# Four fed steps in every unit of a selective scan, with two elementwise sums made by TensorE in PSUM

### What is the reference?

```python
def mamba_block(x, inproj, convw, convb, xproj, dtw, dtb, Alog, Dp, outw):
    xi, z = jnp.split(x @ inproj.T, 2, axis=-1)
    xc = ...                                   # causal convolution over time
    xi = jax.nn.silu((xc + convb[None, :, None]).transpose(0, 2, 1))
    dbc = xi @ xproj.T
    delta = jax.nn.softplus(dbc[..., :DTR] @ dtw.T + dtb)
    Bm = dbc[..., DTR:DTR + N]
    Cm = dbc[..., DTR + N:]
    A = -jnp.exp(Alog)
    dA = jnp.exp(delta[..., None] * A)
    bx = (delta * xi)[..., None] * Bm[:, :, None, :]
    def step(h, t):
        da, b_, c = t
        h = da * h + b_
        return (h, jnp.einsum('bdn,bn->bd', h, c))
    _, ys = lax.scan(step, h0, ...)            # over time
    y = ys.transpose(1, 0, 2) + Dp * xi
    return y * jax.nn.silu(z) @ outw.T
```

### Which lines change?

Steps 3, 7, 11 and 15 of each unit are fed (before: 3 and 7, and all four in the last unit only; the first unit had none and has 11 and 15 now). The sum of the step sizes' two parts is made by two accumulating matmuls into PSUM and copied by ScalarE. ScalarE writes the high part straight into the stack; the low part is made in PSUM as input minus high part and copied by ScalarE. The DMA moves into the stack are gone except in the first unit, and only rows 96 to 127 of the input are stored in DRAM. The input product on GpSimd stands behind step 9 instead of 7.

```diff
-FED, FED_LAST = (3, 7), (3, 7, 11, 15)
+FED, FED_LAST = (3, 7, 11, 15), (3, 7, 11, 15)
...
     if isinstance(unit[0], int) and unit == (0, 0):
-        return ()
+        return FED[2:]
...
         def pool_share(eng, ops, unit, s):
-            if s == 6:
-                eng.wait_ge(dt_log, w + 1)
-                eng.wait_ge(dl_stored, 16 * w)
-                ops.tensor_tensor(dl, dl, scr_c, ALU.add).then_inc(dt_made, 1)
-            if s == 7:
-                eng.wait_ge(dt_made, w + 1)
...
+            if s == 9:
+                eng.wait_ge(prep_read, prep_no(unit, K_DL, 1))
+                eng.wait_ge(uu_stored, 32 * w)
                 ops.tensor_tensor(uu, dl, xi[b], ALU.mult).then_inc(u_made, 1)
-            if s == 10:
-                eng.wait_ge(hi_made, w + 1)
...
-                ops.tensor_tensor(lo[:, :], uu, hi[:, :].bitcast(F32), ALU.subtract).then_inc(lo_made, 1)
...  SyncE, prepare
-                if s == 7:
-                    sp.wait_ge(dt_made, w + 1)
+                if s == 8:
+                    sp.wait_ge(prep_read, prep_no(unit, K_DL, 1))
                     sp.dma_start(dl_hbm[b], dl).then_inc(dl_stored, 16)
-                if s == 9:
+                if s == 11:
                     store_inputs(unit)
-                if s == 10:
-                    move(hi, hi_made, stack_moved, unit, 0)
-                if s == 12:
-                    move(lo, lo_made, stack_moved, unit, 1)
...
+                sp.dma_start(uu_hbm[b, FED_ROWS:P - 2 * GR], uu[FED_ROWS:P - 2 * GR, :]).then_inc(uu_stored, 16)
+                sp.wait_ge(dl_stored, 16 * w + 16)
+                sp.dma_start(uu_hbm[b, P - 2 * GR:P], uu[P - 2 * GR:P, :]).then_inc(uu_stored, 16)
...  ScalarE, prepare
+                if s in (7, 8):
+                    half = s - 7
+                    act.wait_ge(prep_mm, prep_no(unit, K_DL, half))
+                    nc.scalar.copy(dl[:, half * H:(half + 1) * H], (low_bank, p_bank)[half][:, :]).then_inc(prep_read, 1)
...
-                if s == 9:
+                if s == 10:
                     act.wait_ge(u_made, w + 1)
-                    act.wait_ge(stack_moved, 64 * w)
-                    act.wait_ge(lo_made, w)
-                    nc.scalar.copy(hi[:, :], uu).then_inc(hi_made, 1)
+                    for side in range(2):
+                        made = nc.scalar.copy(stack[b][0:D, side * T:(side + 1) * T], uu[side * D:(side + 1) * D, :])
+                    made.then_inc(hi_made, 1)
...
+                if s == 13:
+                    for half, src in enumerate(prep_bank):
+                        act.wait_ge(prep_mm, prep_no(unit, K_LO, half))
+                        for side in range(2):
+                            at = side * T + half * H
+                            kept = nc.scalar.copy(stack[b][D:2 * D, at:at + H], src[side * D:(side + 1) * D, :])
+                        kept.then_inc(prep_read, 1)
...  TensorE, prepare
+                if s in (6, 7):
+                    half = s - 6
+                    n, dst = prep_no(unit, K_DL, half), (low_bank, p_bank)[half]
+                    pe.wait_ge(dt_log, w + 1)
...
+                    nc.tensor.matmul(dst[:, :], ident, dl[:, half * H:(half + 1) * H], start=True, stop=False)
+                    nc.tensor.matmul(dst[:, :], ident, scr_c[:, half * H:(half + 1) * H], start=False, stop=True) \
+                        .then_inc(prep_mm, 1)
...
+                if s == 12:
+                    pe.wait_ge(hi_made, w + 1)
+                    for half, dst in enumerate(prep_bank):
+                        n = prep_no(unit, K_LO, half)
+                        pe.wait_ge(prep_read, n - 2)
+                        nc.tensor.matmul(dst[:, :], ident, uu[:, half * H:(half + 1) * H], start=True, stop=False)
+                        for side in range(2):
+                            at = side * T + half * H
+                            last = nc.tensor.matmul(dst[:, :], minus[:, D - side * D:3 * D - side * D],
+                                                    stack[b][0:D, at:at + H], start=False, stop=(side == 1))
+                        last.then_inc(prep_mm, 1)
...
+                if s == 13:
+                    pe.wait_ge(uu_stored, 32 * w + 32)
```

More of the change, by code:

```diff
@@ L67 @@
             14: (15, 16)}
-PER_BLOCK = 25
+PER_BLOCK = 33
 ARENA = 33000
@@ L79 @@
 DIRECT = 4
-FED, FED_LAST = (3, 7), (3, 7, 11, 15)
+FED, FED_LAST = (3, 7, 11, 15), (3, 7, 11, 15)
 DUMMIES = 6
 Q = H // 2
-K_XI, K_DT, K_DP, K_OUT, K_Z, K_MS, K_B, K_C = range(8)
+K_XI, K_DT, K_DP, K_OUT, K_DL, K_Z, K_MS, K_B, K_LO, K_C = range(10)
 YZ = 0
@@ L109, in fed_steps @@
     if isinstance(unit[0], int) and unit == (0, 0):
-        return ()
+        return FED[2:]
     return FED_LAST if isinstance(unit[0], int) and unit == (BLOCKS - 1, 1) else FED
 def fed_no(unit, s):
-    return 4 * unit[0] + (2 * unit[1] - 1 + fed_steps(unit).index(s))
+    return 8 * unit[0] + (4 * unit[1] - 1 + FED_LAST.index(s))
 def fed_turn(unit, s):
-    k = fed_steps(unit).index(s)
-    return k % 2, 2 * unit[0] + (unit[1] + k // 2)
+    k = FED_LAST.index(s)
+    if k % 2 == 0:
+        return 0, 4 * unit[0] + (2 * unit[1] + k // 2)
+    return 1, 4 * unit[0] + (2 * unit[1] + k // 2)
 def driven_no(unit, s):
@@ L129, in driven_no @@
         return done
-    return 2 * (STEPS - 2) * unit[0] + ((STEPS - 2) * unit[1] + 2 + done)
+    return 2 * (STEPS - 4) * unit[0] + ((STEPS - 4) * unit[1] + 2 + done)
 def first_no(i, b):
-    return PER_BLOCK * i + (2 if b else -11)
+    return PER_BLOCK * i + (2 if b else -15)
 def prep_no(unit, kind, k=0):
@@ L149, in prep_no @@
     if kind == K_MS:
-        return first_no(i, b) - 5
+        return first_no(i, b) - 7
     if kind == K_OUT:
         return first_no(i + 1, b) + 5 - b
-    at = {K_XI: k, K_DT: 2, K_DP: 3 - b + k, K_Z: 6 - b + k, K_B: 9 - b + k, K_C: 11 - b + k}[kind]
+    at = {K_XI: k, K_DT: 2, K_DP: 3 - b + k, K_DL: 6 - b + k, K_Z: 8 - b + k, K_B: 11 - b + k,
+          K_LO: 13 - b + k, K_C: 15 - b + k}[kind]
     if fixed and i == 0 and kind in (K_XI, K_DP):
         at += 1
-    if fixed and unit == (BLOCKS - 1, 1) and kind in (K_B, K_C):
+    if fixed and unit == (BLOCKS - 1, 1) and kind in (K_B, K_LO, K_C):
         at -= 1
@@ L174 @@
 OUT_STEP = 5
+FED_ROWS = 96
 def is_last(unit):
@@ L261, in tower_kernel @@
         w_z = sb("w_z", [P, DI])
+        minus = sb("minus", [D, 3 * D], F32R)
         w_dt = sb("w_dt", [P, DI])
@@ L498, in pool_share, with first_low @@
             b, w = unit[1], unit_no(unit)
-            if s == 6:
-                eng.wait_ge(dt_log, w + 1)
-                eng.wait_ge(dl_stored, 16 * w)
-                ops.tensor_tensor(dl, dl, scr_c, ALU.add).then_inc(dt_made, 1)
-            if s == 7:
-                eng.wait_ge(dt_made, w + 1)
-                if not (isinstance(w, int) and w == 1):
-                    eng.wait_ge(uu_stored, 16 * (w - 1))
-                ops.tensor_tensor(uu, dl, xi[b], ALU.mult).then_inc(u_made, 1)
-            if s == 10:
-                eng.wait_ge(hi_made, w + 1)
-                if not (isinstance(unit[0], int) and w == 0):
-                    eng.wait_ge(stack_moved, 64 * w)
-                ops.tensor_tensor(lo[:, :], uu, hi[:, :].bitcast(F32), ALU.subtract).then_inc(lo_made, 1)
+            if s == 9:
+                eng.wait_ge(prep_read, prep_no(unit, K_DL, 1))
+                eng.wait_ge(uu_stored, 32 * w)
+                ops.tensor_tensor(uu, dl, xi[b], ALU.mult).then_inc(u_made, 1)
+        def first_low(eng, ops):
+            eng.wait_ge(hi_made, 1)
+            ops.tensor_tensor(lo[:, :], uu, hi[:, :].bitcast(F32), ALU.subtract).then_inc(lo_made, 1)
         block = ctx.enter_context(nc.Block())
@@ L554, in slot @@
                 unit, t = (cur, s + 3) if s + 3 < STEPS else (nxt, s + 3 - STEPS)
[L555 to L562, removed]
                 if unit is not None:
@@ L572, in slot @@
                         .then_inc(dl_spread[t % A_RING], 16)
+                into, f = (cur, s + 4) if s + 4 < STEPS else (nxt, s + 4 - STEPS)
+                if into is not None and f in fed_steps(into):
+                    n, g = step_no(into, f), group_of(f)
+                    sp.wait_ge(hc_summed, n + 1 - H_RING)
+                    sp.dma_start(hst[f % H_RING],
+                                 uu_hbm[into[1], g * GR:(g + 1) * GR, :].unsqueeze(0).to_broadcast([NS, GR, T])) \
+                        .then_inc(uu_spread[fed_turn(into, f)[0]], 16)
                 if s == 9 and cur is not None and cur[1] == 0:
@@ L592, in prepare @@
-                if s == 12:
-                    move(lo, lo_made, stack_moved, unit, 1)
             def store_inputs(unit):
-                sp.wait_ge(u_made, unit_no(unit) + 1)
-                sp.dma_start(uu_hbm[unit[1]], uu).then_inc(uu_stored, 16)
-            def move(src, made, moved, unit, k):
                 b, w = unit[1], unit_no(unit)
-                sp.wait_ge(made, w + 1)
```

(78 more changed lines are left out.)

### What did one profiled run look like?

How to read it: one execution, slowest core, us unless ns; L and a number is a source line. 1 busy time by engine, 2 the same in 40 slices (tenths; PEclk the granted TensorE clock), 3 DMA queues, 4 the chain that set the end, 5 groups by cost and what they waited for, 6 DMA issues and landing times.

```text
span 610.2 us, 6316 instructions
## 1 busy us (share of the span) xinstructions
PE 448.4 (73%) x1786; PEld 173.1 (28%) x1786; DVE 539.0 (88%) x524; ACT 328.4 (54%) x454; POOL 484.3 (79%) x231
## 2 busy tenths in 40 slices
PE   4579886676877668776758677666679726999995
PEld 2246322221222223222212222222244213233432
DVE  5656978899999999999999999999998999689684
ACT  1348877486557547755854686476744522222121
POOL 5432659989979997997999799889968966466881
PEclk9997996888788697879788886978779866899998
DMA  7712947997987899799879989997987879048001
GB/s 111 41 55 73 226 119 210 231 240 203 227 210 192 245 199 238 187 242 217 191 219 220 226 198 250 211 196 201 238 212 188 220 184 233 21 101 193 2 1 35
DMA packets 34182, 106.90 MB, mean 175 GB/s; under 512 B 6384, under 2 KB 8432, under 8 KB 34032
## 3 DMA queue, kind: packets, MB, share of 16 engines
q1 hardware_dynamic: 33648, 106.11, 72.5%
q0 software_dynamic: 512, 0.53, 2.6%
HBM read 89.32 MB, written 8.91 MB: 161 GB/s over the span
## 4 chain that ended last, share of the span: by engine, by line
DVE 27%; issue 27%; PE 23%; POOL 10%; DMA 5%; ACT 5%; DVEq 1%; SPq 1%; POOLq 0%; ACTq 0%
DVE u L1359 13%; PE u L1929 8%; DVE arena L1377 6%; POOL arena L686 6%; DVE arena L1373 3%; DMA stack<-lo 2%; PE y L1730 2%; DMA arena<-dl_hbm 1%; PE p_bank L1546 1%; POOL arena L507 1%; POOL arena L658 1%; PE u L1756 1%; ACT arena L1013 1%; DMA arena<-in_table,idx_u 1%; POOL arena L502 1%
## 5 line engine op out<-in xcount | busy, mean ns | idle before, releaser
L686 POOL TENSOR_TENSOR arena<-arena 128x1024 f32<-128x1024 f32 x128 | 301.0, 2365 | 39.8 <-DVE arena L1377 29.2
L1377 DVE TENSOR_TENSOR_SCAN arena<-arena,u 128x1024 f32<-128x1024 f32 x112 | 256.1, 2287 | 17.6 <-ACT arena L1013 6.2
L1013 ACT ACTIVATE arena<-arena,a_cur 128x1024 f32<-128x1024 f32 x110 | 125.8, 1147 | 102.4 <-DMA arena<-dl_hbm 102.1
L1756 PE MATMUL u<-stack,sel 128*128 128x512 f32 x216 | 103.7, 567 | 98.4 <-DVE arena L1377 83.0
L1359 DVE TENSOR_TENSOR u<-u,arena 128x1024 f32<-128x1024 f32 x112 | 135.3, 1208 | 4.5 <-PE u L1573 3.0
L1756 PEld LDWEIGHTS u<-stack,sel 128*128 128x128 f32 x216 | 41.1, 225 | 187.2 <-DVE arena L1377 136.6
L1730 PE MATMUL y<-arena,cst 128*32 128x512 f32 x512 | 81.5, 726 | 12.7 <-POOL arena L686 12.7
L1929 PE MATMUL u<-arena 128*64 128x512 f32 x256 | 59.3, 607 | 1.0 <-DVE arena L1499 1.0
L721 POOL TENSOR_TENSOR arena<-arena 128x1024 f32<-128x1024 f32 x12 | 28.3, 2363 | 14.1 <-PE u L1929 14.1
L692 POOL TENSOR_TENSOR arena<-arena 128x1024 f32<-128x1024 f32 x16 | 37.9, 2372 | 1.5 <-DMA arena<-uu_hbm 1.4
L1373 DVE TENSOR_TENSOR_SCAN arena<-u,arena 128x1024 f32<-128x1024 f32 x16 | 36.4, 2273 | 0.0
(11 more groups left out here) (378 smaller groups left out, 696.0 us busy)
## 6 DMA issues: line engine op xcount, KB each, us to landing
arena<-dl_hbm SPq DMA_DIRECT2D x126, 512.0 KB, 5.7
arena<-uu_hbm SPq DMA_DIRECT2D x16, 512.0 KB, 6.9
arena<-x_hbm SPq DMA_DIRECT2D x16, 512.0 KB, 11.9
dl_hbm<-arena SPq DMA_DIRECT2D x8, 512.0 KB, 4.7
stack<-hi SPq DMA_DIRECT2D x16, 256.0 KB, 6.9
stack<-lo SPq DMA_DIRECT2D x16, 256.0 KB, 8.2
uu_hbm<-arena SPq DMA_DIRECT2D x7, 512.0 KB, 5.0
wraw<-in_wpack SPq DMA_DIRECT2D x4, 385.5 KB
```

The source lines that it names most:

```text
L686: nc.gpsimd.tensor_tensor(hst[t % H_RING], hst[t % H_RING], crep[unit[1]], ALU.mult).then_inc(hc_done, 1)
L1013: nc.scalar.activation(decay, dta[t % A_RING], ACT.Exp, scale=a_cur[:, g:g + 1]).then_inc(dta_ready, 1)
L1377: nc.vector.tensor_tensor_scan(hst[s % H_RING], dta[s % A_RING], u_pair[s % 2][:, :], 0.0, ALU.mult, ALU.add).then_inc(scan_done, 1)
L1756: last = nc.tensor.matmul(u_pair[t % 2][:, half * H:(half + 1) * H], sel[:, SEL + g * P:SEL + (g + 1) * P], stack[b][:, o:o + H], start=Tr ...
```

### How fast was the old version?

| what | value |
|---|---|
| median of 3 runs | 610.69 us (610.68 to 611.54) |
| the profiled execution | 612.03 us, span 610.2 us |
| VectorE (DVE) busy | 539.0 us, 88% |
| GpSimd (POOL) busy | 484.3 us, 79% |
| TensorE (PE) busy | 448.4 us, 73% |
| ScalarE (ACT) busy | 328.4 us, 54% |
| mean granted TensorE clock | 0.86 |
| DMA | 106.90 MB, 175 GB/s over the span |

### What did the forecast say?

VectorE was taken to set the pace between about 120 and 480 us, with GpSimd next. From 610.7 us, 16.9 us of multiplies came off and 8.4 us of waits were added: 602.2 us, predicted as 602, range 593 to 611.

### What happened to the run time?

The kernel now needs 1.9% more time.

The changed kernel took 622.77 us in the median of 4 runs (621.11 to 624.74), beside 611.12 us for the kernel before: a ratio of 1.0188, 95% interval 1.0147 to 1.0229. The profiled execution took 621.11 us, its span is 619.3 us (before 610.2 us).

What follows compares the result with a forecast made beforehand.

Steps and rivals of the forecast that it cites:

- VectorE sets the pace, and 14 multiplies go: Between about 120 and 480 us VectorE is busy nearly end to end; dropping 14 multiplies of 1.21 us saves 16.9 us.
- GpSimd's load stays and the DMA engines set no new limit: Per unit GpSimd gains two fed products, loses two others, staying about 50 us; DMA exchanges about 1.4 MB for 1 MB.
- 1.2 us of waits per unit, 8.4 us in all: Estimated VectorE time lost per unit to the new order of work, counted for seven units.
- The chain: Late input product, ScalarE's half stacks ahead of step 12's decay, late copies of B, low part ahead of step 14's input.
- step 14's input behind the low part: On TensorE the low part precedes step 14's input, which before the change ended at 275.8 us and was wanted at 278.4.
- a low part of 3.7 us: On TensorE, two full-precision matmuls and two fast pairs: 2 x 1.12 + 2 x 0.73 = 3.7 us.
- a slack of 2.6 less 1.2 us: Slack of step 14's input, 2.6 us before the change, less what the shorter step 11 takes, a multiply of 1.21 us.
- The units are alike: The loss estimated for one unit, 1.2 us, was taken seven times, giving 8.4 us.
- The slower outcome that was named, 622 us from 4 us of waits per unit: VectorE stalls 4 us per unit, 28 - 17 gives 622 us; chance 0.20 of slower by over 0.2%.
- its three causes: Late input product, low part, and a fed product behind a GpSimd backlog, each stalling VectorE; together 4 us per unit.

### Why was the prediction wrong?

Outright: VectorE saved its 14 multiplies, some 17 us, and waited about 28 us longer, because the work that replaced the other engines' adds was put into the in-order streams of ScalarE and TensorE ahead of what VectorE needs at steps 12 to 14. In the middle of the kernel the waits just ate the saving. The loss came from the two ends, most of it from the last two units, where two things met on the way to step 14's input: two table loads on ScalarE, and behind them the low part on TensorE. Moving either away took most of it back: with the table loads and the gate function between them alone moved behind step 15 the kernel took 613.01 us against 622.77, and the last two units 113.75 us in place of 123.55; with the low part alone put one step later it took 613.98 us, and the last two units 116.46.

The forecast was 602 us, from 610.7 less 16.9 us of multiplies plus 8.4 us of new waits; the kernel took 622.77.

- **VectorE sets the pace, and 14 multiplies go: right.** 112 driven multiplies became 98, and VectorE's busy time fell by 15.5 us, 16.9 forecast.
- **GpSimd's load stays and the DMA engines set no new limit: right.** GpSimd was busy 484.9 us after 484.3, no fed scan waited, and GpSimd waited 0.3 us for spread rows.
- **1.2 us of waits per unit, 8.4 us in all: the step that failed.** The waits rose by 27.9 us. In the five middle units VectorE's waits for ScalarE and TensorE rose by 12.8 us, about 2.5 us per unit, twice the estimate and a little more than the 11.8 us saved there. The chain was the one described, but only its last link, step 14's input behind the low part, had been given a slack. The same delay also passed through step 12's decay and step 13's input: 2.1 and 6.3 of the 14.6 us. Nor did the 1.2 us follow from the numbers beside it: a low part of 3.7 us into a slack of 2.6 less 1.2 us leaves 2.3 us, or 0.8 if the 1.55 us that TensorE idled ahead of that input are taken off. And the 3.7 us was a price at the full clock. In three of the seven units that prepare another, the first, the second and the seventh, the low part ran at half the clock and took 6.1 to 6.3 us; these three hold 12.4 of the 15.0 us that VectorE waited for step 14's input.
- **That these waits come from order** is shown by what was moved. Without the added fed steps the same five units had no wait at all. With the low part one step later they took 272.17 us in place of 275.70, and with the high part moved behind the work it had delayed as well, 266.75 us, against 275.23 before the change. The last figure is of one execution: with the same two moves and those at the ends the five units took 277.49 us, as the waits came back at the next unit's first input.
- **The units are alike: wrong, and this turned a draw into a loss.** The forecast multiplied one unit by seven. The last two units became 7.8 us longer (5.0 the seventh, 2.8 the eighth) and the start 4.1 us. While the last unit is prepared, in the seventh, ScalarE also loads two tables for the gate. Before, the input product stood at step 7 and the loads had slack: no wait followed them. After, they stood between the high part and step 12's decay. VectorE waited 3.7 us there, and TensorE, left idle 4.86 us, then ran the low part at half the clock, and VectorE waited 4.68 us more for step 14's input behind it. With the loads moved these two waits were none and 1.26 us.
- **The start.** There the preparation is squeezed into fewer steps, and TensorE reached the sum of the step sizes before ScalarE had made it: TensorE idled 6.2 us with step 9's input behind it, and VectorE waited 4.29 us. A second wait, 4.22 us, was for step 14's input behind the low part at the lower clock. With that sum put one step later the first wait only moved to step 10 (4.57 us). Without the added fed steps the start took 79.20 us too, so it is the moved work that makes it longer; in the seven traces of changed kernels it took 76.3 to 84.2 us, against 73.34 in the one before. Which part of the work has to go to shorten it is open.
- **The slower outcome that was named, 622 us from 4 us of waits per unit,** met the total, with waits of 27.9 us for its 28. Two of its three causes came, the late input product and the low part. The third, a fed product late behind a backlog on GpSimd, did not: no fed scan waited. And the waits were 2.5 us per unit in the middle and large at the ends, so that the figure fits so closely is in part luck.

On the table loads: the Trainium skill, page "ScalarE: Activation LUTs", section "What ACT_TABLE_LOAD costs", gives about 1283 ns for a load and about 1380 ns for a drain with it. The trace agrees with the load (1.28 us each) and shows no drain here: first load, gate function and second load follow one another from 437.87 to 441.52 us, 3.65 us in all.

What stays open: why the four reorderings together (613.32 us) are no faster than the table loads' alone (613.01 us), and why none of these orders was measurably faster than the kernel before (611.3 us). In the profiled execution of the four together the low part, put behind step 13, held up the next unit's first input by 3.7 to 5.4 us in three of five units; whether it meets the lower clock differed from unit to unit and was not controlled. Open too is what lengthened the eighth unit by 2.8 us, with a wait of 3.07 us for ScalarE near its start where it had been 0.28.

### What carries over to other kernels?

When work moves from an engine with spare time to one whose instructions the pacing engine waits for, its busy time is the lesser price; ask for every such part what stands behind it in that engine's order, and when its own input comes. Count the odd units, the first and the last, by themselves: a part that was hidden there, such as a table load, may lose its slack when its neighbour moves. Taking time from the pacing engine also makes all its deadlines earlier, and shows waits that the old pace had covered.

### What did the runs show of the hardware?

TensorE's granted clock had a large part in the size of these waits. The same low part (two full-precision matmuls and two fast pairs) took 6.2 us from 167.3 to 173.5 us at a granted clock of 0.50, where the wait for step 14's input was 3.53 us, and 3.7 us from 279.25 to 282.95 us, where the mean clock of the stretch was 0.91 and the wait 0.54 us; the waits at steps 12 and 13 were the same in both units (0.70 and 1.27 us). 0.50 is the lower level, 1.2 GHz.

In the seventh unit the clock was 0.50 after TensorE had idled 4.86 us, and 1.00 (2.4 GHz) where it had idled 1.22 us. The 3.7 us of table loads and gate function cost more than themselves: with them moved, the last two units were 9.8 us shorter. But the idle time just before does not tell the clock by itself. In the second unit TensorE had last idled 1.91 us, and the low part ran at 0.50 throughout; in the sixth it had last idled 2.80 us, and the stretch of the low part (388.2 to 392 us) had a mean of 0.88. That the long idle of the seventh unit brought the clock down is therefore likely, not shown.
